# Grouped attention: two copies of the split context, the next one loaded and split by GpSimd in four pieces

**Trace summary.** The page is one execution under the profiler, slowest core; times in us unless marked ns, Lnnn a source line. Parts: engine busy times, 40 slices in busy tenths (PEclk is TensorE's granted clock), DMA queues, the critical chain, the costliest instruction groups (busy, mean ns, idle before and its releaser), DMA issues. The chain is left out here.

```text
span 5285.1 us, 83408 instructions
## 1 busy us (share of the span) xinstructions
PE 4743.3 (90%) x29848; PEld 3522.9 (67%) x29848; DVE 3856.2 (73%) x5212; ACT 3187.4 (60%) x4815; POOL 2611.7 (49%) x1723
## 2 busy tenths in 40 slices
PE   6999999999977899699999969775999999999987
PEld 5777777777756677456666659554777777777766
DVE  5898898889874333567776646335988899898874
ACT  5777777777752445356665620234777777777762
POOL 3777777777751322111111142002777777777761
PEclk9999999999988999799999979997999999999998
DMA  1000000000000000222222200111000000000000
GB/s 53 7 1 7 7 1 7 7 7 1 1 17 16 12 0 0 50 40 44 44 49 41 30 34 0 66 44 37 2 6 7 7 1 7 7 7 1 1 4 29
DMA packets 34995, 92.96 MB, mean 18 GB/s; under 512 B 12896, under 2 KB 22368, under 8 KB 33504
## 3 DMA queue, kind: packets, MB, share of 16 engines
q1 hardware_dynamic: 34656, 88.47, 7.5%
HBM read 55.80 MB, written 2.10 MB: 11 GB/s over the span
## 5 line engine op out<-in xcount | busy, mean ns | idle before, releaser
L736 POOL TENSOR_TENSOR L_attn_sums<-L_attn_sums,L_attn_probs 128x1024 f32<-128x1024 f32 x512 | 1226.5, 2396 | 93.1 <-POOL L_attn_sums L736 70.0
L1010 ACT ACTIVATE L_attn_probs<-L_attn_ps_s,L_attn_bias_now 128x512 f32<-128x512 f32 x1664 | 1103.7, 688 | 122.0 <-PE L_attn_ps_s L773 101.6
L914 DVE TENSOR_TENSOR L_attn_ps_x<-L_attn_probs,L_attn_ps_x 128x512 f32<-128x512 f32 x1408 | 979.0, 695 | 156.5 <-ACT L_attn_probs L1010 112.5
L926 DVE TENSOR_TENSOR L_attn_probs<-L_attn_probs,L_attn_ps_x 128x3072 f32<-128x3072 f32 (+2 forms) x384 | 933.6, 2459 | 86.0 <-PE L_attn_ps_x L822 86.0
L1016 ACT ACTIVATE L_attn_probs<-L_attn_probs 128x3072 f32<-128x3072 f32 (+2 forms) x384 | 775.2, 2052 | 141.5 <-DVE L_attn_probs L926 138.3
L809 PE MATMUL L_attn_ps_u<-L_attn_probs,L_attn_v_sb 128*64 128x256 f32 (+1 forms) x6656 | 776.3, 384 | 0.0
L771 PE MATMUL L_attn_ps_s<-L_attn_g_hi,L_attn_ctx_hi 128*128 128x512 f32 x1664 | 712.7, 428 | 43.8 <-ACT L_attn_probs L1010 40.6
L1536 ACT ACTIVATE L_cross_probsT<-L_cross_ps_st 128x512 f32<-128x512 f32 (+1 forms) x832 | 491.9, 597 | 339.2 <-PE L_cross_ps_st L1280 321.1
L773 PE MATMUL L_attn_ps_s<-L_attn_g_hi,L_attn_ctx_lo 128*128 128x512 f32 x1664 | 665.6, 400 | 0.0
L772 PE MATMUL L_attn_ps_s<-L_attn_g_lo,L_attn_ctx_hi 128*128 128x512 f32 x1664 | 665.0, 400 | 0.0
L1418 DVE TENSOR_REDUCE L_cross_part<-L_cross_ps_s 128x1 f32<-128x804 f32 x512 | 497.3, 992 | 212.5 <-PE L_cross_ps_s L1267 210.0
(11 more groups left out here) (285 smaller groups left out, 9000.5 us busy)
## 6 DMA issues: line engine op xcount, KB each, us to landing
L_cross_kx<-A SPq DMA_DIRECT2D x256, 100.5 KB, 2.8
L_attn_ctx_in<-in_ctxT SPq DMA_DIRECT2D x16, 804.0 KB, 4.3
memory_ctx<-in_ctx SPq DMA_DIRECT2D x8, 832.0 KB, 5.9
Bw<-in_ctxT SPq DMA_DIRECT2D x8, 804.0 KB, 4.6
memory_ctxT<-in_ctxT SPq DMA_DIRECT2D x8, 804.0 KB, 4.3
A<-in_L_mlp_w SPq DMA_DIRECT2D x4, 1024.0 KB, 5.9
X<-in_x SPq DMA_DIRECT2D x1, 2048.0 KB, 8.3
L_norm_wq<-in_L_w_wq SPq DMA_DIRECT2D x2, 1024.0 KB, 7.8
```

The source lines that it names most:

```text
L736: pool.tensor_tensor(both, both, p[:, k:k + 2, :], ALU.add).then_inc(added_up, 1)
L914: dve.tensor_tensor(high[:, :] if k == KT - 1 else ps_x[:, :], tile, ps_x[:, :], ALU.max).then_inc(maxed, 1)
L926: dve.tensor_tensor(s, s, ps_x[:, :].unsqueeze(1).to_broadcast([P, count, W]), ALU.subtract).then_inc(shifted, 1)
L1010: act.activation(probs[j % 2][:, k, :], ps_s[(KT * j + k) % 4][:, :], ACT.Identity, bias=bias_now[:, k:k + 1]).then_inc(taken, 1)
```

**Timings so far.**

| what | value |
| --- | --- |
| time, median of 3 runs | 5297.0 us (5295.46 to 5300.74) |
| the profiled execution's span | 5285.1 us |
| busy PE / DVE / ACT / POOL | 90% / 73% / 60% / 49% |
| scores to `probs` (L1010, ACT) | 1664 x 688 ns |
| running maximum (L914, DVE) | 1408 x 695 ns |
| `shift` (L926, DVE) | 384 x 2459 ns, mean of three sizes |
| exponential (L1016, ACT) | 384 x 2052 ns, mean of three sizes |
| first add of a slot (L731, POOL) | 128 x 2396 ns, 280.9 us idle before them, all ended by ACT's L1016 |
| context loads | 16 of 804 KB, median 4.3 us to landing |

**Task.**

```python
qn = layernorm(x, ln_q_g, ln_q_b)
q = qn @ Wq * scale
kv = media @ Wkv
k, v = jnp.split(kv, 2, axis=-1)
...
sim = jnp.einsum('bhid,bhjd->bhij', q, k)
sim = jnp.where(media_mask[:, None, None, :], sim, neg_inf)
attn = jax.nn.softmax(sim, axis=-1)
out = jnp.einsum('bhij,bhjd->bhid', attn, v)
...
attn_out = out @ Wo
x = x + jnp.tanh(attn_gate) * attn_out
```

**Patch.** Both halves of the context are held twice, by the batch's parity, and the raw context becomes two buffers of a quarter each (402 columns). The next batch's quarters are loaded one by one, and GpSimd splits one in each of slots 2 to 5, behind its other splits and ahead of its adding-up. ScalarE and VectorE split only the first batch, also by quarters. The bias is read where it lies, and its copy per batch is dropped.

```diff
-        ctx_in = ph.sb("ctx_in", [P, S_EVEN])
-        ctx_hi = ph.sb("ctx_hi", [P, KT * P], F32R)
-        ctx_lo = ph.sb("ctx_lo", [P, KT * P], F32R)
+        ctx_in = [ph.sb(f"ctx_in{i}", [P, CHUNK]) for i in range(2)]
+        ctx_hi = [ph.sb(f"ctx_hi{i}", [P, KT * P], F32R) for i in range(2)]
+        ctx_lo = [ph.sb(f"ctx_lo{i}", [P, KT * P], F32R) for i in range(2)]
...
+        PIECES = len(EVEN_CHUNKS)
+        PIECE_IN = {2: 0, 3: 1, 4: 2, 5: 3}
...
 # SyncE
-            load(0)
+            load(0, 0)
+            load(0, 1)
...
-            for b in range(1, B):
-                sp.wait_ge(ctx_ready, b)
-                load(b)
+            for n in range(2, PIECES * B):
+                sp.wait_ge(ctx_ready, n - 1)
+                load(n // PIECES, n % PIECES)
...
 # GpSimd
+            def split_context(b, piece):
+                if piece == 0 and b > 1:
+                    pool.wait_ge(scored, KT * NJ * (b - 1))
+                    pool.sem_inc(pool_passed, 1)
+                    pool.wait_ge(v_made, FILLS * (b - 1))
+                    pool.sem_inc(pool_passed, 1)
+                pool.wait_ge(ctx_loaded[piece % 2], 16 * ((PIECES * b + piece) // 2 + 1))
+                pool.sem_inc(pool_passed, 1)
+                split(hi_part(b, piece), lo_part(b, piece), raw(b, piece), ctx_ready)
...
                 if j % 2 == 0 and not (last and j == NJ - 2):
-                    split_wv((j // 2 + 1) % (NJ // 2), done + 1)
+                    split_wv((j // 2 + 1) % (NJ // 2))
+                if j in PIECE_IN and not last:
+                    split_context(b + 1, PIECE_IN[j])
                 add_up(J, j, first)
...
 # TensorE
-                    pe.wait_ge(ctx_ready, b + 1)
+                    pe.wait_ge(ctx_ready, PIECES * (b + 1))
...
 # VectorE
                 highest(J)
-                if j == NJ - 1 and not last:
-                    context_low(b + 1)
-                    place_bias(b + 1)
                 shift(J, j, 0)
...
-            place_bias(0)
-            context_low(0)
+            for piece in range(PIECES):
+                first_context_low(piece)
...
 # ScalarE
-                               bias=bias_now[:, k:k + 1]).then_inc(taken, 1)
+                               bias=bias[:, KT * b + k:KT * b + k + 1]).then_inc(taken, 1)
...
-                if j == 0:
-                    act.wait_ge(bias_ready, b + 1)
-                    act.sem_inc(act_passed, 1)
...
-                if j == NJ - 1 and not last:
-                    context_high(b + 1)
...
-            context_high(0)
+            for piece in range(PIECES):
+                first_context_high(piece)
```

More of the change, by code:

```diff
@@ L9 @@
+import itertools
 from contextlib import ExitStack
@@ L619, in grouped_attention_phase @@
         bias = ph.sb("bias", [P, B * KT])
-        bias_now = ph.sb("bias_now", [P, KT])
         ones = ph.sb("ones", [P, width])
@@ L642, in grouped_attention_phase @@
         ps_m = ph.ps("ps_m", [P, BANK])
-        ctx_loaded = ph.sem("ctx_loaded")
+        ctx_loaded = [ph.sem(f"ctx_loaded{i}") for i in range(2)]
         masks_loaded = ph.sem("masks_loaded")
         bias_made = ph.sem("bias_made")
-        bias_ready = ph.sem("bias_ready")
         consts_ready = ph.sem("consts_ready")
@@ L682, in grouped_attention_phase, with raw, hi_part, lo_part @@
         ADDS = 7
+        PIECES = len(EVEN_CHUNKS)
+        PIECE_IN = {2: 0, 3: 1, 4: 2, 5: 3}
+        def raw(b, piece):
+            return ctx_in[piece % 2][:, :]
+        def hi_part(b, piece):
+            c, w = EVEN_CHUNKS[piece]
+            return ctx_hi[b % 2][:, c:c + w]
+        def lo_part(b, piece):
+            c, w = EVEN_CHUNKS[piece]
+            return ctx_lo[b % 2][:, c:c + w]
         def drive(eng, slot):
@@ L694, in _, with load @@
         def _(sp):
-            def load(b):
-                sp.dma_start(ctx_in[:, :], io["ctxT"][bass.ds(b, 1), :, :].rearrange("a c s -> (a c) s")).then_inc(ctx_loaded, 16)
-            load(0)
+            def load(b, piece):
+                c, w = EVEN_CHUNKS[piece]
+                sp.dma_start(raw(b, piece), io["ctxT"][b:b + 1, :, c:c + w].rearrange("a c s -> (a c) s")).then_inc(ctx_loaded[piece % 2], 16)
+            load(0, 0)
+            load(0, 1)
             sp.dma_start(mask_in[:, :], io["mask"]).then_inc(masks_loaded, 16)
@@ L700, in _, with split @@
             sp.dma_start(pads[:, :], io["pads"]).then_inc(masks_loaded, 16)
-            for b in range(1, B):
-                sp.wait_ge(ctx_ready, b)
-                load(b)
+            for n in range(2, PIECES * B):
+                sp.wait_ge(ctx_ready, n - 1)
+                load(n // PIECES, n % PIECES)
         @block.gpsimd
         def _(pool):
-            SPLITS = 1 + NJ + NJ // 2
-            def split(hi, lo, src, ready, done):
+            splits = itertools.count(1)
+            def split(hi, lo, src, ready):
@@ L710, in split @@
                 pool.tensor_copy(hi, src).then_inc(halves, 1)
-                pool.wait_ge(halves, done)
+                pool.wait_ge(halves, next(splits))
                 pool.sem_inc(pool_passed, 1)
                 pool.tensor_tensor(lo, src, hi.bitcast(F32), ALU.subtract).then_inc(ready, 1)
[L715 to L719, removed]
@@ L721, in split_wv, with split_x, split_a @@
-            def split_wv(i, done):
-                split(wv_hi[i % 2][:, :], wv_lo[i % 2][:, :], st.Wv[:, 2 * i * P:(2 * i + 2) * P], wv_ready, done)
+            def split_x(b):
+                split(x_hi[:, :, :], x_lo[:, :, :], st.XT[:, :, bass.ts(b, Q)], x_ready)
+            def split_a(j):
+                split(a_hi[:, :, :], a_lo[:, :, :], st.A[:, :, j * HG * C:(j + 1) * HG * C], a_ready)
+            def split_wv(i):
+                split(wv_hi[i % 2][:, :], wv_lo[i % 2][:, :], st.Wv[:, 2 * i * P:(2 * i + 2) * P], wv_ready)
@@ L745, in slot @@
                 J = NJ * b + j
-                done = SPLITS * b + 5 + j + (j + 1) // 2 + (j == NJ - 1)
                 if not (last and j == NJ - 1):
@@ L750, in slot @@
                 if j == NJ - 2 and not last:
-                    split_x(b + 1, done)
-                    done = done + 1
+                    split_x(b + 1)
                 if not (last and j >= NJ - 2):
-                    split_a((j + 2) % NJ, done)
+                    split_a((j + 2) % NJ)
                 if j % 2 == 0 and not (last and j == NJ - 2):
-                    split_wv((j // 2 + 1) % (NJ // 2), done + 1)
+                    split_wv((j // 2 + 1) % (NJ // 2))
+                if j in PIECE_IN and not last:
+                    split_context(b + 1, PIECE_IN[j])
                 add_up(J, j, first)
-            split_x(0, 1)
-            split_a(0, 2)
-            split_wv(0, 3)
+            split_x(0)
+            split_a(0)
+            split_wv(0)
             pool.wait_ge(g_made, 1)
-            split_a(1, 4)
+            split_a(1)
             drive(pool, slot)
@@ L767, in _, with scores @@
         def _(pe):
-            def scores(j, k):
+            def scores(b, j, k):
                 keys = slice(k * P, (k + 1) * P)
                 out = ps_s[(KT * j + k) % 4][:, :]
-                pe.matmul(out, ctx_hi[:, keys], g_hi[:, :], start=True, stop=False)
-                pe.matmul(out, ctx_hi[:, keys], g_lo[:, :], start=False, stop=False)
-                pe.matmul(out, ctx_lo[:, keys], g_hi[:, :], start=False, stop=True).then_inc(scored, 1)
+                pe.matmul(out, ctx_hi[b % 2][:, keys], g_hi[:, :], start=True, stop=False)
+                pe.matmul(out, ctx_hi[b % 2][:, keys], g_lo[:, :], start=False, stop=False)
+                pe.matmul(out, ctx_lo[b % 2][:, keys], g_hi[:, :], start=False, stop=True).then_inc(scored, 1)
             def make_g(b, J, j, heads_of):
@@ L797, in make_v @@
                     c = slice(k * P, k * P + w)
-                    pe.matmul(out, ctx_hi[:, c], wv_hi[i % 2][:, :], start=True, stop=False)
-                    pe.matmul(out, ctx_hi[:, c], wv_lo[i % 2][:, :], start=False, stop=False)
-                    ins = pe.matmul(out, ctx_lo[:, c], wv_hi[i % 2][:, :], start=False, stop=True)
+                    pe.matmul(out, ctx_hi[b % 2][:, c], wv_hi[i % 2][:, :], start=True, stop=False)
+                    pe.matmul(out, ctx_hi[b % 2][:, c], wv_lo[i % 2][:, :], start=False, stop=False)
+                    ins = pe.matmul(out, ctx_lo[b % 2][:, c], wv_hi[i % 2][:, :], start=False, stop=True)
                 ins.then_inc(v_made, 1)
@@ L851, in slot @@
                         pe.wait_ge(taken, KT * J + (k - 2 if k < KT - 1 else k - 3))
-                    scores(j, k)
+                    scores(b, j, k)
                     if k == 4 and finishing:
@@ L930, in g_low, with first_context_low @@
                 dve.tensor_tensor(g_lo[:, :], ps_m[:, :], g_hi[:, :].bitcast(F32), ALU.subtract).then_inc(g_ready, 1)
[L932 to L937, removed]
+            def first_context_low(piece):
```

(23 more changed lines are left out.)

**Forecast.** The prediction took a chain over VectorE, ScalarE and TensorE to set each attention slot. From 5297 us it took 24 us for fourteen boundaries and added 3 us for loads at phase starts: 5276 us, range 5262 to 5289 us.

**Outcome.** The kernel needs nearly the same time, 0.44% less.

| kernel | median | lowest to highest | runs |
| --- | --- | --- | --- |
| before | 5297.12 us | 5286.61 to 5304.17 us | 20 |
| after | 5273.22 us | 5250.89 to 5298.86 us | 20 |

The ratio is 0.9956, with a 95% interval of 0.994 to 0.9972: 24 us shorter. The runs of the kernel after lie in three clusters: seven at 5251 to 5258 us, five at 5267 to 5277 us, eight at 5285 to 5299 us. The mean granted clock of TensorE goes with the time: 0.951 to 0.954 of full speed in the first cluster, 0.948 to 0.949 in the second, 0.943 to 0.947 in the third. The execution that was profiled is of the last cluster (5284.5 us, span 5282.7 us), so its span hardly differs from that of before, and the stages have to be read one by one. A slot is measured from one VectorE copy of the first score tile (L911 before, L936 after) to the next.

The account below looks back on a forecast made before the run.

Parts of the forecast that it names:

- VectorE's work at the batch boundary lay on the path: Last slot of a batch in grouped attention: removing VectorE's low half and bias copy gains 24 us over fourteen boundaries.
- a collision with GpSimd's cast in a third of the boundaries: Batch boundaries: beside a GpSimd cast the low half took 2.78 us, gaining about 2.35 us there, else some 1.4 us.
- ScalarE's high half was not on the path: Last slot of a batch: the high half falls before ScalarE's 4.37 us wait for VectorE, so removing it gains nothing.
- GpSimd's splitting of the pieces is free: Grouped attention: 56 pieces of 402 columns, about 1.0 us each and half that for the cast, never reach the path.
- The slack of some 6 us: Slot 6, with as much splitting already: GpSimd's sums are ready some 6 us before TensorE uses them.
- loads in series cost 3 us in all: Each attention phase's start: pieces 2 and 3 load only after the first two are split, some 1.5 us each phase.
- The rest of the kernel would keep its time: Outside the grouped attention: the sum 5297 - 24 + 3 has no term for any other stage.

**Why the prediction was right, and where its sum was not.**

The prediction was 5276 us and the median 5273 us. The mechanism it named is right, but the closeness of the number is luck: the gain in the attentions was twice as large as forecast, and about half of it was lost in a stage that the prediction did not look at.

- **VectorE's work at the batch boundary lay on the path.** Right: with the bias copy alone dropped, slot 7 fell from 24.1 to 23.0 us, and with one subtraction of the low half's size put back into the kernel after it rose from 22.1 to 23.0 us. The work was priced at 24 us by taking the low half at its median of 1.82 us, the bias copy at the 0.57 us of the one boundary that was read, and a collision with GpSimd's cast in a third of the boundaries. In fact VectorE lost time to GpSimd in all 14, and to the last addition of the slot, not to the cast: in two the addition began first and lengthened the low half to 2.8 or 2.9 us, in 12 the low half began first and the copy behind it waited for the addition, 1.25 us for 13 columns. Slot 7 fell from 24.1 to 22.1 us, so this term is 14 x 2.0 = 28 us.
- **ScalarE's high half was not on the path.** Right: slot 7 took 22.96 us in most batches both in the kernel before without the copy, where ScalarE still makes the high half there, and in the kernel after with a subtraction put back, where it does not.
- **The clock at the start of a batch was missing.** While VectorE was late, TensorE idled 2.3 us with its score banks full, and its granted clock then stood at half for 3.4 us in the first slot behind each of the 14 boundaries. The change took the idle time to 1.3 us and the falls away: slot 0 went from 25.1 to 23.5 us, 14 x 1.6 = 22 us. Twenty-four idle matmuls (2.9 us) put there in the kernel before, with the context split as it was, brought the same slot to 23.6 us in 12 of 14 batches, and with the bias copy alone removed the slot took 25 us in the 6 batches with a fall and 23.5 us in the 8 without.
- **GpSimd's splitting of the pieces is free.** Right: splitting every piece twice left the attentions at 1426 and 1427 us. The slack of some 6 us that the prediction read in slot 6, between GpSimd's sums and their use by TensorE, is one batch's; most have 3.9 us, which was enough.
- **At the start of each attention, loads in series cost 3 us in all.** Right in kind: they cost 2.2 to 2.3 us per attention, 4.5 us in all. Loading all four pieces at once, with the bias made later, took it back.
- **The rest of the kernel would keep its time.** The sum took this for granted, and it was wrong. The self-attention of the second layer, which the change does not touch, took 437.5 us in the profile and not 395.0 us, with two stretches of 48 us at half clock, each after a wait of 2.0 to 2.3 us for exponentials. The runs lie in clusters about 20 us apart, from 5251 to 5299 us; nine idle matmuls in each of these waits brought all five runs to 5255 to 5259 us, while in the kernel before the same matmuls gained nothing.

The sum as measured: 28 + 22 us gained in the attentions (49.5 us by their length) less 4.5 us at their starts gives 5252 us, which is where the lowest cluster lies; none, one or two falls of the clock in the self-attention add 0, 21 or 43 us, 21 us in the median. The two profiled executions add up in the same way: 5285.1 - 49.5 + 4.5 + 42.5 = 5282.6 us, and the span was 5282.7 us. So the main cause of the measured gain is that VectorE's boundary work left the path, which gave 28 us in slot 7 and 22 us through the clock of slot 0; that the whole came out 24 us shorter and not 45 us is due to the falls in the self-attention.

What stays open: why the kernel before so rarely has such falls. Its 20 runs spread over 18 us; of 65 more, measured beside the variants, one lay 17 us above the next (5320.34 us, mean granted clock 0.944 where the others have 0.948 to 0.953). Delaying its self-attention by 10 us gave one run of ten nearly 30 us above the next, and bringing the start in the kernel after close to that of before left half of the runs some 24 us above the rest. Chance from run to run plays a part; whether the time of the start does was not shown, and what else does was not found. Nor was it found why a wait of 2.2 to 2.3 us ahead of slot 0 was followed by a fall in 14 of 14 batches of one kernel and in 5 or 6 of 14 of others, and why two falls began behind a wait of only 0.9 us in the kernel with the idle matmuls. Differences of 5 to 10 us between kernels without falls were not explained either.

**What to carry to other kernels.**

Price an operation by all its instances, not by the one in the window that was read: a copy of 13 columns cost 1.25 us because it waited for an addition of GpSimd's. When two engines get in each other's way, look at which operation began first: here 0.06 us decided which one was lengthened. A delay on the path can cost twice, once as itself and once more when TensorE idles behind it and loses its clock, so look at the granted clock just behind each wait. And when a change shifts later stages in time, compare those stages as well; a few idle matmuls in a wait of 2 us (1.9 us of them here) are a cheap insurance where the clock falls behind it.

**What the runs showed of the hardware that was not expected.**

- A wait of about 2 us of a TensorE that is otherwise busy was in part of the cases followed by a fall of the granted clock from full speed to half (2.4 to 1.2 GHz): for 3.4 us in the attention, at a cost of 1.6 us, and for 48 us in the self-attention, at a cost of about 21 us. In the longer falls TensorE was busy for the whole 48 us and still stayed at half speed. A wait of 1.3 us in the attention was followed by a fall in none of 84 batches.
- The Trainium skill, "TensorE: Matmul & The Clock Gate", section "Terms", puts the cost of a throttled stretch at its length times one minus the granted share. An estimate by that is 1.7 us for 3.4 us at half and 24 us for 48 us; the measured 1.6 and 21 us agree roughly.
- Whether a wait is followed by a fall differs from run to run: the runs of the kernel that splits every piece twice lay at 5247 to 5250 us and at 5287 to 5297 us, five of each, with mean granted clocks of 0.953 to 0.954 and of 0.944 to 0.946.
- VectorE and GpSimd held each other up in SBUF, and the one that began second waited: GpSimd's addition of 512 columns took 1.28 us alone and 2.90 us when VectorE's two-input operation of 1608 columns had begun 0.06 us ahead of it; that operation took 1.82 us alone and 2.78 us when the addition had begun 0.20 us ahead. A copy of 13 columns took 0.16 us alone and 1.25 us behind that addition.
